# Token pruning, attention and experts: later weight loads, expert splits spread into the first attention

## What was changed

The loads of the third piece of w_qkv (k = 2) and of expert 0 are issued behind the wait for the gather and the load of x for the next group. Of the piece's splits, ScalarE's runs after the first two feature copies and VectorE's after the scores of the next group, where both lay before. The high splits of expert weights 0 to 2, which ran before the projection, run within it, from its third eviction by ScalarE on, with those of 3 to 8; those of 9, 10 and 11 move into the first three pairs of heads of the first attention. Of VectorE's low splits 0 stays in the projection, and 1, 2, 6, 7, 8 move into the first five pairs of heads of the first attention. GpSimd keeps 3, 4, 5 in the projection and does 9, 10, 11 after the second gather has landed. Nothing is changed in the later steps.

```diff
--- before.py
+++ after.py
@@ -317,12 +317,11 @@
             bcast(bias_r[:, :], routing_bias, "ld_bias")
             sp.dma_start(rows_r,
                          router_w.rearrange("d e -> (d e)").partition_broadcast(TT)).then_inc(S["ld_bias"], 16)
-            load_piece(2)
-            load_expert(0)
 
             sp.wait_ge(S["ld_h"], 16 * NT)
             load_x(Group(None, 1))
-            for e in range(1, NE):
+            load_piece(2)
+            for e in range(NE):
                 load_expert(e)
             sp.dma_start(w_o[:, :, :], w_out.rearrange("(c p) d -> p c d", p=128)).then_inc(S["ld_small"], 16)
             align_v(Group(None))
@@ -672,6 +671,8 @@
                         high_hidden(g + -1, 2 * k - 1)
                     if ffn and k < PH:
                         high_hidden(g + -1, 2 * k)
+                    if not ffn and k < 3:
+                        split_experts(9 + k)
                 if nxt:
                     features(xT, 0, 1, S["xt_pe"], g + 1, S["xev_a"])
                     features(xT, 1, 2, S["xt_pe"], g + 1, S["xev_a"])
@@ -696,18 +697,17 @@
 
             first = Group(None)
             centre(first)
-            for k in range(NPQ):
-                split_weights(k)
-            for m in range(3):
-                split_experts(m)
+            split_weights(0)
+            split_weights(1)
             rest_twice(first, "x")
             centre(first + 1)
             features(xT, 0, 1, S["xt_pe"], first, S["xev_a"])
             features(xT, 1, 2, S["xt_pe"], first, S["xev_a"])
+            split_weights(2)
             for i, n in enumerate(ACT_OUT):
                 projected(first, n)
-                if 3 <= i < len(EP):
-                    split_experts(i)
+                if 2 <= i < 11:
+                    split_experts(i - 2)
             step(first, False, True, True)
             step(first + 1, True, True, True)
             with act.Fori(2, NG - 2) as i:
@@ -959,6 +959,8 @@
                         normalise_tile(h, "x", 2 * (k - 4))
                     if attn and k < PH:
                         normalise_weights(g, 2 * k + 1)
+                    if attn and not ffn and k < 5:
+                        split_low_expert((1, 2, 6, 7, 8)[k])
 
                     if nxt and k == 1:
                         wait(dve, S["ld_h"], g + 1, 16 * NT, 16 * NT)
@@ -1036,8 +1038,8 @@
             masks(first)
             v.memset(row0[:, :], 0.0).then_inc(S["f_row"], 1)
             kept_numbers(first)
-            for k in range(NPQ):
-                split_low(k)
+            split_low(0)
+            split_low(1)
             dve.wait_ge(S["ld_bias"], 48)
             for e in range(E):
 
@@ -1050,17 +1052,15 @@
             score_stats(first + 1)
             features_low(xT, (1, 2), S["xev_a"], first, S["xev_d"])
             score_dots(first + 1)
+            split_low(2)
             for n in DVE_OUT:
                 projected(first, n)
-                if n == 3:
-                    for m in range(3):
-                        split_low_expert(m)
+                if n == 7:
+                    split_low_expert(0)
                 if n == 11:
                     for b in range(GB):
                         rank(first + 1, b)
             masks(first + 1)
-            for m in range(6, 9):
-                split_low_expert(m)
             step(first, False, True, True)
             step(first + 1, True, True, True)
             with dve.Fori(2, NG - 2) as i:
@@ -1182,6 +1182,10 @@
             def step(g, ffn, nxt, nxt2, attn=True):
                 if nxt:
                     gather(g + 1)
+                if attn and not ffn:
+                    wait(pool, S["ld_h"], g + 1, 16 * NT, 16 * NT)
+                    for n, m in enumerate((9, 10, 11)):
+                        split_low(m, n + 4, n + 3)
                 if ffn:
                     for c in range(3):
                         low_hidden(g + -1, c)
@@ -1212,8 +1216,8 @@
             ln_rstd(first, "x")
             score_rstd(first + 1)
             residual_bias(first)
-            for n, m in enumerate((3, 4, 5, 9, 10, 11)):
-                split_low(m, n + 1, n + 1 - n // 3)
+            for n, m in enumerate((3, 4, 5)):
+                split_low(m, n + 1, n + 1)
             step(first, False, True, True)
             step(first + 1, True, True, True)
             with pool.Fori(2, NG - 2) as i:
```

## The program it belongs to

```python
xn = (x - mu) * rsqrt(var + LN_EPS) * gamma + beta
scores = einsum('bnd,d->bn', xn, w) + b[0]
k = int(N * 0.7)
_, idx = top_k(scores, k)
h = take_along_axis(x, idx[..., None], axis=1)
# attention
q, k, v = split(layernorm(h) @ w_qkv)
attn = softmax(einsum('bhnd,bhmd->bhnm', q, k) * SCALE)
h = h + einsum('bhnm,bhmd->bhnd', attn, v) @ w_out + b_out
# experts, on y = layernorm(h)
probs = sigmoid(y @ router_w + routing_bias)
combine_w = top 2 of 3, divided by their sum
expert(y) = (silu(y @ gate) * (y @ up)) @ down
h = h + shared expert(y) + sum_e combine_w[e] * routed expert_e(y)
```

## Where the time went without the edit

| | |
|---|---|
| time, median of 3 runs | 2239.57 us (2239.53 to 2240.86) |
| the profiled execution | 2239.39 us, span 2237.6 us |
| mean granted TensorE clock | 0.988 |
| TensorE busy | 2171.4 us (97%) |
| VectorE busy | 1676.1 us (75%) |
| ScalarE busy | 1321.1 us (59%) |
| GpSimd busy | 781.5 us (35%) |

### Its profile

The page is one execution under the profiler, slowest core; times in us unless marked ns, Lnnn a source line. Parts: engine busy times, 40 slices in busy tenths (PEclk is TensorE's granted clock), DMA queues, the critical chain, the costliest instruction groups (busy, mean ns, idle before and its releaser), DMA issues.

```text
span 2237.6 us, 59539 instructions
## 1 busy us (share of the span) xinstructions
PE 2171.4 (97%) x18560; PEld 2072.3 (93%) x18560; DVE 1676.1 (75%) x5336; ACT 1321.1 (59%) x5147; POOL 781.5 (35%) x1179
## 2 busy tenths in 40 slices
PE   3799999999999999999999999999999999999997
PEld 3699999999999999999999999999999999999997
DVE  5587777787777777777777777777777777777765
ACT  4466555666555666555666555666555676555662
POOL 3133333433333333333333333333323333323323
PEclk9699999999999999999999999999999999999998
DMA  7011111001111011110011110011110011110000
GB/s 187 11 28 37 36 36 31 14 26 36 36 36 31 10 31 36 36 35 25 16 31 36 36 35 26 14 31 36 36 33 22 20 32 36 36 32 22 16 21 10
DMA packets 60803, 72.25 MB, mean 32 GB/s; under 512 B 14820, under 2 KB 46820, under 8 KB 60760
## 3 DMA queue, kind: packets, MB, share of 16 engines
q1 hardware_dynamic: 51544, 63.02, 10.4%
q0 software_dynamic: 9216, 8.69, 1.6%
HBM read 28.78 MB, written 8.55 MB: 17 GB/s over the span
## 4 chain that ended last, share of the span: by engine, by line
PE 95%; issue 1%; DMA 1%; ACT 1%; DVE 1%; POOL 0%; SPq 0%; POOLq 0%; DVEq 0%; ACTq 0%
PE ps L485 27%; PE ps L503 15%; PE ps L413 14%; PE ps L516 8%; PE ps L416 8%; PE ps L436 7%; PE ps L444 7%; PE ps L461 7%; PE ps L376 2%; PE ps L358 1%; DMA h<-in_x_dram,idx 1%; DMA qk<-in_L_ffn_router_w_dram 1%; ACT p L623 1%; PE ps L368 0%; POOL h L1115 0%
## 5 line engine op out<-in xcount | busy, mean ns | idle before, releaser
L1174 POOL TENSOR_TENSOR h_lo<-th,h_hi 128x348 fp32r<-128x348 f32 x384 | 356.5, 946 | 460.9 <-ACT h_hi L642 459.9
L623 ACT ACTIVATE p<-ps,nmx 87x87 f32<-87x87 f32 x1536 | 489.4, 337 | 12.5 <-DVE nmx L853 11.2
L485 PE MATMUL ps<-yT,w_hi 128*128 128x348 f32 x1536 | 495.5, 323 | 0.0
L485 PE MATMUL ps<-yT,w_rest 128*128 128x348 f32 x1536 | 369.6, 322 | 0.0
L503 PE MATMUL ps<-w_down,h_hi 128*116 128x384 f32 x1152 | 331.3, 343 | 0.0
L623 ACT ACTIVATION_READ_ACCUMULATOR p<-ps,nmx 87x1 f32 x1536 | 322.1, 210 | 0.0
L485 PEld LDWEIGHTS ps<-yT,w_hi 128*128 128x128 f32 x1536 | 291.7, 190 | 0.0
L1115 POOL DMA_INDIRECT h<-in_x_dram,idx x96 | 126.3, 1316 | 468.4 <-issue 435.6
L485 PE MATMUL ps<-yT,w_lo 128*128 128x348 f32 x768 | 277.0, 361 | 6.3 <-DVE th L875 4.4
L485 PEld LDWEIGHTS ps<-yT,w_rest 128*128 128x128 f32 x1536 | 269.5, 188 | 0.0
L503 PE MATMUL ps<-w_down,h_lo 128*116 128x256 f32 x1152 | 260.8, 281 | 0.0
(11 more groups left out here) (127 smaller groups left out, 4529.0 us busy)
## 6 DMA issues: line engine op xcount, KB each, us to landing
v<-vt SPq DMA_DIRECT2D x64, 240.0 KB
xt<-in_x_dram SPq DMA_DIRECT2D x32, 336.0 KB
v<-vt SPq DMA_DIRECT2D x64, 144.0 KB
out_dram<-acc SPq DMA_DIRECT2D x32, 252.0 KB
v<-vt SPq DMA_DIRECT2D x64, 48.0 KB
v<-vt SPq DMA_DIRECT2D x64, 39.0 KB
v<-vt SPq DMA_DIRECT2D x64, 30.0 KB
h<-in_x_dram,idx POOLq DMA_INDIRECT x96, 4.0
```

What stands on the lines that cost most here:

```text
L485: last = mm(dst, w[:, c0:c0 + 128], yT[:, xk, :], start=(k == 0), stop=(k == 4))
L623: af(p[:, u % 2, b, :], ps[0:KEEP, u % 2, b * KEEP:(b + 1) * KEEP], ACT.Exp, scale=-1.0, bias=nmx[:, u // 2 % 2, u % 2, b:b + 1], accum_ou ...
L1174: q.tensor_tensor(h_lo[:, c, :], th[:, c % 4, :], h_hi[:, c, :].bitcast(F32), ALU.subtract).then_inc(S["h_los"], 1)
```

## On the chip

The kernel needs nearly the same time, 0.29% less.

| | before | changed |
|---|---|---|
| time, median of 9 runs | 2240.52 us (2239.33 to 2241.72) | 2233.94 us (2231.61 to 2235.95) |
| ratio, with its 95% interval | | 0.9971 (0.9961 to 0.9981) |
| the profiled execution | 2239.39 us | 2235.95 us |
| TensorE busy | 2171.4 us | 2173.3 us |

The account below looks back on a forecast made before the run. Behind the first group TensorE is full, so only the prologue and first attention can change, where a single chain sets the time. Gain 3.5 + 5.5 - 2 - 1.5 + 1 = 6.5 us, so 2233.1 us, range 2228.0 to 2237.8.

Parts of the forecast that it names:

- The gather would start 3 us sooner and land 3.5 us sooner, in quieter queues: Prologue: with weight piece three and expert 0 issued later, gather starts about 3 us sooner, lands about 3.5 us sooner.
- the strongest way to the other side: VectorE's low splits at 17.3 to 21.2 hold the gather, nothing won there; about 2242 us; chance of slower 0.05.
- The second half of that way: First attention: contention in every pair of heads costs 8 us against 5.5 gained.
- The third weight piece would come in time: First projection: piece lands about when it starts, is needed only after six of its chunks; no stall expected.
- The row maximum would win 3 us from VectorE's own splits and 2.5 us from masks and small operations: Before the first row maximum: splits leave, 3 us; masks and small operations shorten about 2.5 us; gain about 5.5 us.
- The attention would give back 2 us for VectorE's splits and 1.5 us for GpSimd's beside them: First attention: VectorE's splits cost about 2 us over five pairs; GpSimd's slow VectorE's small operations, about 1.5 us.
- A shorter pause of TensorE might keep its clock up: First attention, clock at 0.50: shorter TensorE idle before it may keep the clock up a while, about 1 us on average.

## Looking back

### Why the prediction was right: the terms missed and cancelled

The forecast was 2233.1 us, a gain of 6.5 us; measured were 2233.94 us and a gain of 6.6 us (ratio 0.9971, 0.9961 to 0.9981). The main cause is at the first row maximum of the first attention, which VectorE takes over the first scores before ScalarE can start the softmax. VectorE reached it at 52.3 us instead of 61.1. Of these 8.8 us, 3.0 are its own low splits (the subtractions that make the low parts of the expert weights), which stood in line before it, and 3.3 are the masks and the small rank operations before them, which GpSimd's subtractions had stretched; 1.9 come from the earlier start of the projection and 0.7 from its opening matmuls. With the splits alone moved into the attention and all loads left where they were, the kernel took 2235.40 us against 2239.32 (ratio 0.9983, 0.9974 to 0.9992); with the loads alone moved, 2238.47 us (0.9997, 0.9988 to 1.0006).

That the total came within 0.1 us is in part luck. The forecast added 3.5 us at the gather, 5.5 at the row maximum, -3.5 in the attention and 1 of clock. The profiles show 1.9 for the first, 6.2 for the second, -2.1 for the third and none for the fourth, and two terms that the forecast did not have: 0.7 us from TensorE's opening matmuls and -0.2 between the first row maximum and the second scores.

- **The gather would start 3 us sooner and land 3.5 us sooner, in quieter queues.** This step was mis-sized: it started 2.0 us sooner, the rows were landed 2.0 us sooner, and the projection started 1.9 us sooner. Two parts of it failed. The router rows' transfer, on which the gather waits, fell from 11.65 us to 9.60 only. Two weight pieces are issued ahead of it, but the second of them had landed by 15.2 us, and the DMA engines were busy for 30% of 14 to 16 us and 12% of 16 to 18; why the rows took until 18.08 is not known. And the last gather took 3.85 us to land against 3.96 before, so the quieter queues gave 0.1 us, not 0.5. Behind the router rows a second limit lay close by: with their wait taken out of the way the gather started at 18.4 us, and its first instruction took 2.30 us beside VectorE's low splits of the weight pieces, so the last one started at 22.7 us, as in the changed kernel. With those splits moved behind the gather as well, the first instruction took 1.53 us and the last one started 0.8 us sooner, but the kernel took 2234.34 us against 2241.06 (ratio 0.9970, 0.9958 to 0.9981), no less than the changed one: the next group's x landed 0.4 us later.
- **That VectorE's low splits hold the gather was named as the strongest way to the other side, at 2242 us.** As put, it was wrong: in the changed kernel the gather started at 19.16 us, in the midst of the splits, and was released by the router rows. In weaker form it is true: the splits do stretch the first gather instruction. The second half of that way, 8 us given back in the pairs of heads, was 2.1 us.
- **The third weight piece would come in time.** Right. ScalarE split it at 34.5 us, the projection needs it from 42 us on, and TensorE did not wait in between.
- **The row maximum would win 3 us from VectorE's own splits and 2.5 us from masks and small operations.** Right in mechanism, and the second part was sized too small: 3.0 and 3.3 us. With only ScalarE's and GpSimd's three splits moved away, the masks took 0.79 us instead of 2.75 and the small operations 0.5 instead of 1.9, and the kernel 2235.93 us against 2239.32 (ratio 0.9986, 0.9977 to 0.9995). Between 56.1 and 58.2 us of the kernel before, TensorE and ScalarE were idle while the masks were stretched, and GpSimd was busy for 1.76 us. A further 0.7 us came from TensorE's projection, whose opening matmuls ran at the slower pace for a shorter time. From its start to the first scores it took 15.75 us in the kernel before and 15.08 in the changed one; in three other kernels with the loads as before it took 15.10, 15.35 and 16.44, so 0.7 us lies within the scatter and is not shown to be the change's doing.
- **The attention would give back 2 us for VectorE's splits and 1.5 us for GpSimd's beside them.** Sized too large in sum, and split wrongly: 2.1 us. VectorE's splits alone, moved into the attention, cost 0.7 us, since most of them fit into its waits, and GpSimd's and ScalarE's alone cost none; 1.4 us arise where both subtract at once, above all in the third pair of heads, where one subtraction of VectorE took 1.66 us instead of 0.56.
- **A shorter pause of TensorE might keep its clock up, 1 us on average.** Wrong. The granted clock was 0.50 through the first attention, as before, though the pause ahead of it was 2.9 us instead of 6.0.

The sum that the rows give is 1.90 (start of the projection) + 0.67 (its opening matmuls) + 3.25 (masks and small operations) + 2.98 (VectorE's splits) - 0.21 (from the first row maximum to the second scores, 3.88 us against 3.67, as ScalarE's last eviction of the projection now ends after the row maximum) - 2.14 (given back in the attention) = 6.45 us at the transposes of the next group, and 6.6 us were measured at the end. One window of the changed kernel in the first attention (us, busy us of PE, PEld, DVE, ACT, POOL, then the granted clock, DMA share, GB/s):

```profile
70.00:80.00 10.00, 5.66 (x47) 4.46 (x45) 6.36 (x17) 5.96 (x30) 1.42 (x3) 0.50 0.01 2
```

The clock is 0.50, the lower level, as in the windows beside it. VectorE is busy for 6.36 us, where it was 4.79 us in the same window of the kernel before: the splits filled what had been waits, and only what was left over reached the chain.

Most of the stretched operations have a form that the Trainium skill names. In its page "SBUF — State Buffer", section "SBUF: two separate sides", VectorE and GpSimd share a pair of ports that goes to one of them for a whole instruction; a VectorE operation with two operands in SBUF needs it against a GpSimd operation that reads SBUF. The trace agrees for the subtractions (0.56 us against 1.24 to 1.66 beside GpSimd's), and for the rank comparisons, which read PSUM and took 0.34 to 0.35 us beside GpSimd's subtractions (50.3 to 52.5 us in the kernel before). It agrees for the two stretched rank operations too: they end at 54.31 and 55.40 us, and the GpSimd subtractions beside them at 54.29 and 55.39. The masks, stretched the most, have one tensor operand. The section counts a VectorE operation in a 2-port performance mode as well; whether the masks ran in one, no run here shows. The first gather instruction reads its row numbers from SBUF and took 2.30 us against 1.53 beside two-operand subtractions, which agrees in direction; that it is the same ports is not shown.

### What to carry to other kernels

Work moved out of a prologue is worth what it leaves behind in line: look for the operation on the chain (here a row maximum on VectorE) and for what stands ahead of it in its engine's order, then for what the other engine that shares SBUF with it does at that moment. Splitting such work between VectorE and GpSimd pays where their instructions do not coincide; in a stretch with idle time on both, each alone cost 0 to 0.7 us and both together 2.1 us. Two parts of a change need not add up: the later loads alone won nothing that can be told from none, in part because they pushed VectorE's and GpSimd's splits together. And behind a late transfer the next limit may lie less than a microsecond away, so taking the transfer away can win nothing.

### What the runs showed of the hardware

- A gather's first instruction on GpSimd took 1.52 and 1.53 us with VectorE nearly idle, and 1.59, 2.10 and 2.30 us beside VectorE's subtractions when started at 19.16, 18.72 and 18.39 us: it ended at 20.7 to 20.8 us in all three, while the subtractions went on to 21.3.
- TensorE's opening matmuls in the projection ran at a slower pace although the granted clock in the rows is 1.00 there. Its timeline in the changed kernel:

```profile
37.01 0.52 PE L415 MATMUL ps<-w_lo,xT 128*116 128x384 f32 x1
37.33 0.52 PE L415 MATMUL ps<-w_hi,xT 128*116 128x384 f32 x1
...
38.39 0.34 PE L415 MATMUL ps<-w_lo,xT 128*116 128x384 f32 x1
38.57 0.34 PE L415 MATMUL ps<-w_hi,xT 128*116 128x384 f32 x1
```

  Matmuls of 384 columns start 0.32 us apart at first, the pace of the lower level (1.2 GHz), and 0.18 us apart later, close to that of the upper one (2.4 GHz). TensorE had stood idle before but for a few transposes. The slower pace lasted about 2.9 us in this profile and 4.3 us in that of the kernel before, and moved the first scores by 0.7 us. The Trainium skill, "TensorE: Matmul & The Clock Gate", Part 1, says that an array that has rested starts at the lower level and that the number of such matmuls varies between runs of one kernel. The start at the lower pace agrees. No kernel was profiled twice here, but the time from the start of the projection to the first scores lies between 15.07 and 16.44 us over the eight kernels, so a single profile decides little below about a microsecond in this stretch.
